# Feed-forward projection phase: keys scaled by ScalarE and GpSimd, half each, rotated tile in three buffers, turned one tile later

## The chip, the cores and the metric

The kernel runs on one core of one Trainium2 chip. The metric is the device time of one execution in microseconds (us). The core has five engines that each work through a queue of their own, in order: TensorE (PE for matmuls, PEld for its weight loads), VectorE (DVE), ScalarE (ACT), GpSimd (POOL) and SyncE (SP, which here only issues DMAs). Engines wait for one another by semaphores.

## The reference, cut to what matters

The model is x = x + A(norm x); x = x + F(norm x); x = x + B(norm x); x = x + F(norm x), on 2048 tokens of width 128. F is a two-layer feed-forward block with local attention, and it is applied twice, so its parts run four times. The part of F that the change touches is the projection to queries, keys and values with normalisation and rotation:

```python
h = shift_token(x)
qkv = h @ wqkv                      # 128 -> 3 x 512
q, k, v = split(qkv), each as 8 heads of 64
q = l2norm(q) * qs;  k = l2norm(k) * ksc      # over the 64 of a head
q = q * cos * scale + rotate_half(q) * sin * scale
k = k * cos / scale + rotate_half(k) * sin / scale
# then attention within windows of 64 and the block before, out projection, MLP
```

## The kernel before, in words

The whole model is one program of phases, each a block in which the engines start together and which ends when all are done. `ffn` (line 1345) runs, for each of two layers, `f_qkv_phase`, `f_band_phase` (attention) and `f_mlp_phase`. So the program has four projection phases, whose tiles are named f00q, f01q, f10q and f11q; all four have the same code.

`f_qkv_phase` (line 877) goes over 16 tiles of 128 tokens. What each engine does with tile t:

- PE: `turn_y` transposes the input tile (L926); `project` multiplies by the weights, q and k into psX (L932, two buffers), v into psV (L936); `turn_qk` transposes the rotated queries, 4 blocks (L943), and the scaled keys, 4 blocks (L947), into the one buffer psR.
- ACT: `take_y` copies the transposed input, shifted by a token, to hT (L868, L869, L874); `take_qkv` squares q and k into sq (L965) and keeps v (L967); `keep` copies both halves of psR into the long tensors QT and KT (L971, L973).
- DVE: `sums` adds the squares per head (L983, 16 sums a row); `rotate` multiplies psX by the cosine and sine tables (L995, L996, L997) and adds the parts into rot, 128x1024 (L1000); `scale_k` multiplies the key half of rot, 8 heads of 64, by the reciprocal norm of each head into kn, 128x512 (L1006). The queries' norms are applied later, in the attention.
- POOL: `norms` clips the sums (L916) and raises them to the power -1/2 into rn (L918); `tables` multiplies the tile's tables by the learnt scales into tabw (L911).

The order on each engine is written out by `pipeline` (line 54): at step i it calls every stage for tile i minus the stage's lag, in the order of the list. Here all steps are unrolled. PE: turn_y 1, project 2, turn_qk 4. ACT: take_y 1, take_qkv 2, keep 4. DVE: sums 2, rotate 2, scale_k 3. POOL: norms 3, tables 1. So DVE's queue reads sums(t), rotate(t), scale_k(t-1), sums(t+1), and PE's reads turn_y(t+2), project(t+1), turn_qk(t-1), turn_y(t+3).

Waits that matter: `project(t)` needs the parts of rotate(t-2) done, since psX has two buffers. `rotate` needs the tile's table and, for L1000, that tile t-2 has been turned, since rot has two buffers. `turn_qk(t)` needs rot(t), kn(t) and that ACT has kept tile t-1. `tables(t)` needs the parts of rotate(t-2). L911 and L916 to L918 are on POOL, whose queue issues no DMA in this phase; SP only issues the loads of later weights at the phase's start (L902).

Of the kernel before, what the change touches and what calls it, by code (L numbers as in the profile page):

```python
# [15 lines left out]
ACT = mybir.ActivationFunctionType  # L16
ALU = mybir.AluOpType
AX = mybir.AxisListType

P = 128  # L20
D = 128
S = 2048
NT = S // P
# [5 lines left out]
F_HEADS, F_HD, F_INNER, F_DEPTH = 8, 64, 512, 2  # L29
# [7 lines left out]
def wait(eng, sem, n, base=0):  # L37

    if isinstance(n, int) and n <= 0:
        return  # L40
    eng.wait_ge(sem, n + base)
# [42 lines left out]
class Space:  # L84
# [11 lines left out]
    def sem(self, name):  # L96

        return LAUNCH.ctx.enter_context(self.nc.semaphore(f"{self.prefix}_{name}"))
# [7 lines left out]
def bc(ap, axis, n):  # L106

    ap = ap.unsqueeze(axis)
    shape = list(ap.shape)
    shape[axis] = n  # L110
    return ap.broadcast_to(shape)
# [707 lines left out]
class QkvSems:  # L819


    def __init__(self, sem):
        self.yT_done = sem("yT_done")
        self.hT_ready = sem("hT_ready")
        self.qkv_done = sem("qkv_done")
        self.qk_done = sem("qk_done")
        self.v_ready = sem("v_ready")
        self.sq_ready = sem("sq_ready")
        self.ss_done = sem("ss_done")
        self.rot_part = sem("rot_part")  # L830
        self.rot_done = sem("rot_done")
        self.tab_ready = sem("tab_ready")
        self.ss_clipped = sem("ss_clipped")
        self.rn_done = sem("rn_done")
        self.k_scaled = sem("k_scaled")
        self.turned = sem("turned")
        self.q_kept = sem("q_kept")
        self.k_kept = sem("k_kept")
        self.padded = sem("padded")
# [37 lines left out]
def f_qkv_phase(nc, prefix, g, k, run, loads, loaded):  # L877


    base = run * NT  # L880
    with ExitStack() as ctx:
        m = Space(nc, ctx, prefix)
# [4 lines left out]
        tabw = m.sb("tabw", [P, 2, 4, F_HD])  # L887
        part_c = m.sb("part_c", [P, 2 * F_INNER])
        part_s = m.sb("part_s", [P, 2 * F_INNER])
        rot = m.sb("rot", [P, 2, 2 * F_INNER])  # L890
        kn = m.sb("kn", [P, 2, F_INNER])
        psT = m.ps("psT", [P, BANK])
        psX = m.ps("psX", [P, 2, 2, BANK])
# [1 line left out]
        psR = m.ps("psR", [P, 2, BANK])  # L895
        block = ctx.enter_context(nc.Block())
        H2 = F_HD // 2

        @block.sync
        def _(sp):  # L900
# [3 lines left out]
        @block.gpsimd  # L904
        def _(pool):
            pool.memset(g.KT[:, :, 0:HALO_F], 0.0)
            pool.memset(g.V[:, 0, :], 0.0).then_inc(k.padded, 1)

            def tables(t, s):
                wait(pool, k.rot_part, 3 * (t - 1), 3 * base)  # L910
                pool.tensor_tensor(tabw[:, s], g.tab[:, t], g.sc4[:], ALU.mult).then_inc(k.tab_ready, 1)  # L911

            def norms(t, s):
                pool.wait_ge(k.ss_done, t + 1 + base)
                wait(pool, k.rn_done, t, base)
                pool.tensor_scalar(ssc[:], ss[:, s, :], 1e-24, None, ALU.max).then_inc(k.ss_clipped, 1)  # L916
                pool.wait_ge(k.ss_clipped, t + 1 + base)
                pool.tensor_tensor(g.rn[:, t, :], ssc[:], bc(g.mhalf[:, 0], 1, 2 * F_HEADS), ALU.pow).then_inc(k.rn_done, 1)  # L918

            pipeline(pool, NT, [(norms, 3), (tables, 1)], tail=NT)  # L920

        @block.tensor
        def _(pe):
            def turn_y(t, s):
                wait(pe, k.hT_ready, 3 * t, 3 * base)
                pe.transpose(psT[:, 0:P], g.y[:, t, :], g.ident[:]).then_inc(k.yT_done, 1)  # L926

            def project(t, s):
                pe.wait_ge(k.hT_ready, 3 * t + 3 + 3 * base)
                wait(pe, k.rot_part, 3 * (t - 1), 3 * base)  # L930
                for c in range(2):
                    last = pe.matmul(psX[:, s, c, :], hT[:, s, 0:P], g.wqkv[:, c * BANK:(c + 1) * BANK],  # L932
                                     start=True, stop=True)
                last.then_inc(k.qk_done, 1)
                wait(pe, k.v_ready, t, base)
                pe.matmul(psV[:], hT[:, s, 0:P], g.wqkv[:, 2 * BANK:3 * BANK], start=True, stop=True)\  # L936
                  .then_inc(k.qkv_done, 1)

            def turn_qk(t, s):
                pe.wait_ge(k.rot_done, t + 1 + base)  # L940
                wait(pe, k.q_kept, t, base)
                for j in range(4):
                    pe.transpose(psR[:, 0, j * P:(j + 1) * P], rot[:, s, j * P:(j + 1) * P], g.ident[:])  # L943
                pe.wait_ge(k.k_scaled, t + 1 + base)
                wait(pe, k.k_kept, t, base)
                for j in range(4):
                    last = pe.transpose(psR[:, 1, j * P:(j + 1) * P], kn[:, s, j * P:(j + 1) * P], g.ident[:])  # L947
                last.then_inc(k.turned, 1)

            pipeline(pe, NT, [(turn_y, 1), (project, 2), (turn_qk, 4)], tail=NT)  # L950
            pe.wait_ge(loaded, 16 * len(loads) + 16 * len(loads) * run)

        @block.scalar
        def _(act):
            act.wait_ge(k.padded, 1 + run)

            def take_y(t, s):
                act.wait_ge(k.yT_done, t + 1 + base)
                wait(act, k.qkv_done, t - 1, base)
                shifted_copy(act, hT, psT, s, t, g.zcol, k.hT_ready, base)  # L960

            def take_qkv(t, s):
                act.wait_ge(k.qk_done, t + 1 + base)
                wait(act, k.ss_done, t - 1, base)
                act.activation(sq[:, s, :].rearrange("p (a n) -> p a n", a=2), psX[:, s], ACT.Square).then_inc(k.sq_ready, 1)  # L965
                act.wait_ge(k.qkv_done, t + 1 + base)
                act.copy(g.V[:, t + 1, :], psV[:]).then_inc(k.v_ready, 1)  # L967

            def keep(t, s):
                act.wait_ge(k.turned, t + 1 + base)  # L970
                act.copy(g.QT[:, :, t * P:(t + 1) * P], psR[:, 0, :].rearrange("p (c n) -> p c n", c=4))\  # L971
                   .then_inc(k.q_kept, 1)
                act.copy(g.KT[:, :, t * P + HALO_F:(t + 1) * P + HALO_F], psR[:, 1, :].rearrange("p (c n) -> p c n", c=4))\  # L973
                   .then_inc(k.k_kept, 1)

            pipeline(act, NT, [(take_y, 1), (take_qkv, 2), (keep, 4)], tail=NT)

        @block.vector
        def _(dve):
            def sums(t, s):  # L980
                dve.wait_ge(k.sq_ready, t + 1 + base)
                wait(dve, k.ss_clipped, t - 1, base)
                dve.tensor_reduce(ss[:, s, :], sq[:, s, :].rearrange("p (h d) -> p h d", d=F_HD),  # L983
                                  axis=AX.X, op=ALU.add).then_inc(k.ss_done, 1)

            def rotate(t, s):
                r4 = psX[:, s].rearrange("p a (h d) -> p a h d", h=F_HEADS)
                c4 = part_c[:].rearrange("p (a h d) -> p a h d", a=2, h=F_HEADS)
                s4 = part_s[:].rearrange("p (a h d) -> p a h d", a=2, h=F_HEADS)
                cos = bc(tabw[:, s, 0:2, :], 2, F_HEADS)  # L990
                sin = bc(tabw[:, s, 2:4, :], 2, F_HEADS)
                dve.wait_ge(k.sq_ready, t + 1 + base)
                dve.wait_ge(k.tab_ready, t + 1 + base)
                wait(dve, k.rot_done, t, base)
                dve.tensor_tensor(c4, r4, cos, ALU.mult).then_inc(k.rot_part, 1)  # L995
                dve.tensor_tensor(s4[:, :, :, 0:H2], r4[:, :, :, H2:], sin[:, :, :, 0:H2], ALU.mult).then_inc(k.rot_part, 1)  # L996
                dve.tensor_tensor(s4[:, :, :, H2:], r4[:, :, :, 0:H2], sin[:, :, :, H2:], ALU.mult).then_inc(k.rot_part, 1)  # L997
                dve.wait_ge(k.rot_part, 3 * t + 3 + 3 * base)
                wait(dve, k.turned, t - 1, base)
                dve.tensor_tensor(rot[:, s, :], part_c[:], part_s[:], ALU.add).then_inc(k.rot_done, 1)  # L1000

            def scale_k(t, s):
                dve.wait_ge(k.rn_done, t + 1 + base)
                dve.wait_ge(k.rot_done, t + 1 + base)
                wait(dve, k.turned, t - 1, base)
                dve.tensor_tensor(kn[:, s, :].rearrange("p (h d) -> p h d", h=F_HEADS),  # L1006
                                  rot[:, s, F_INNER:].rearrange("p (h d) -> p h d", h=F_HEADS),
                                  bc(g.rn[:, t, F_HEADS:], 2, F_HD), ALU.mult).then_inc(k.k_scaled, 1)

            pipeline(dve, NT, [(sums, 2), (rotate, 2), (scale_k, 3)], tail=NT)  # L1010


class BlockSems:
# [841 lines left out]
```

## Time and profile before

| what | us |
|---|---|
| median of 3 runs | 2757.38 (2754.68 to 2758.07) |
| the profiled execution, its own time | 2756.85 |
| its span in the trace | 2755.1 |
| busy in the span: PE, DVE, POOL, ACT | 2372.6, 1715.3, 1486.4, 1391.0 |
| the four projection phases, from their first instructions to the next phase's first work | 103.4, 103.3, 103.1, 103.0 |

The busy shares are means over very different phases: in the longest one, the second attention, PE is busy nearly all the time; in the projection phases DVE is. A phase's time is read in the phase. To read it: the groups by line put together the instructions of one line of the code with their count and busy time; the timeline gives each instruction's start and duration, and in brackets the time its engine sat idle before it and what ended that; the view by stretches gives each engine's busy time between two moments, with the granted clock of TensorE.

### The profile page before, as it was taken

To read this page: it belongs to the slowest core of one execution; us is meant where nothing else is said; L and a number is where in the kernel's file an instruction comes from. 1 tells how busy PE (TensorE), PEld (TensorE's weight loads), DVE (VectorE), ACT (ScalarE), POOL (GpSimd) and SP (SyncE) were. 2 spreads that over 40 slices of the span, in tenths; PEclk is the share of its full clock that TensorE was granted. 3 is DMA by queue.
4 is the path that set the end of the run, shared out by engine and by line. 5 is a ranking of instruction groups with operands and counts; after the bars stand their busy time and mean duration, and the time that the engine had idled before them with its cause. 6 is when DMAs were issued, how large, how long until landed. Compare 5 with 4: busy or idle time off the path is not lost. (4 is left out here: it accounts for less than half of the span.)

```text
span 2755.1 us, 49686 instructions
## 1 busy us (share of the span) xinstructions
PE 2372.6 (86%) x19160; PEld 1309.7 (48%) x19160; DVE 1715.3 (62%) x2425; ACT 1391.0 (50%) x3120; POOL 1486.4 (54%) x870
## 2 busy tenths in 40 slices
PE   3676478876976999999999999999999957887697
PEld 2454236744863444444444444444444423774486
DVE  6655795587565555556555655556556359558755
ACT  3553257754952444444444444444444435775595
POOL 3000260154021888888888888888888956015402
PEclk9786699998985999999999999999999989899898
DMA  2100002100200000000000000000000000210021
GB/s 75 41 4 2 26 0 52 27 13 20 45 27 9 1 1 1 1 1 1 1 1 1 1 1 1 1 1 1 1 1 1 1 26 1 52 27 13 20 44 30
DMA packets 37696, 39.16 MB, mean 14 GB/s; under 512 B 14724, under 2 KB 26136, under 8 KB 37464
## 3 DMA queue, kind: packets, MB, share of 16 engines
q1 hardware_dynamic: 37464, 35.98, 5.3%
q8 instruction: 156, 2.56, 0.4%
q14 instruction: 76, 0.62, 0.1%
HBM read 15.52 MB, written 1.05 MB: 6 GB/s over the span
## 5 line engine op out<-in xcount | busy, mean ns | idle before, releaser
L1516 POOL TENSOR_TENSOR bh_acc<-bh_acc,bh_pt 128x1024 f32<-128x1024 f32 x448 | 1057.4, 2360 | 164.3 <-ACT bh_pt L1734 115.1
L1654 DVE TENSOR_REDUCE bh_mx<-bh_psM 128x2 f32<-128x1024 f32 x512 | 625.7, 1222 | 466.4 <-PE bh_psM L1546 466.4
L1734 ACT ACTIVATE bh_pt<-bh_psS 128x1024 f32<-128x1024 f32 x512 | 524.2, 1024 | 596.1 <-PE bh_psS L1564 577.6
L1561 PE MATMUL bh_psS<-bh_qT,bh_kT 64*128 64x512 f32 x2048 | 525.4, 591 | 0.0
L1576 PE MATMUL bh_psO<-bh_pt,bh_v 128*64 128x512 f32 x2048 | 495.7, 605 | 0.0
L1564 PE MATMUL bh_psS<-bh_row,bh_sel 64*128 64x512 f32 x1024 | 408.1, 792 | 0.0
L1546 PE MATMUL bh_psM<-bh_kr,bh_qr 64*128 64x512 f32 x1024 | 236.2, 456 | 14.9 <-DVE bh_mx L1654 13.3
L1576 PEld LDWEIGHTS bh_psO<-bh_pt,bh_v 128*64 128x64 f32 x2048 | 124.3, 136 | 241.5 <-issue 152.7
L1561 PEld LDWEIGHTS bh_psS<-bh_qT,bh_kT 64*128 64x128 f32 x2048 | 193.8, 186 | 88.8 <-issue 62.4
L1546 PEld LDWEIGHTS bh_psM<-bh_kr,bh_qr 64*128 64x128 f32 x1024 | 99.8, 189 | 244.5 <-issue 240.0
L1667 DVE RECIPROCAL bh_psW<-bh_psW 128x128 f32<-128x128 f32 x128 | 121.6, 954 | 87.0 <-PE bh_psW L1587 87.0
L1564 PEld LDWEIGHTS bh_psS<-bh_row,bh_sel 64*128 64x128 f32 x1024 | 97.6, 186 | 123.0 <-issue 123.0
L203 POOL TENSOR_SCALAR f0n_var<-f0n_var 128x4 f32<-128x4 f32 x4 | 1.5, 378 | 228.9 <-DVE f0n_var L188 228.9
L1512 POOL TENSOR_TENSOR bh_acc<-bh_pt 128x1024 f32<-128x1024 f32 x32 | 75.1, 2348 | 87.8 <-ACT bh_pt L1734 87.8
L591 ACT ACTIVATE aw_probs<-aw_biased,aw_nb 128x96 f32<-128x96 f32 x256 | 73.0, 365 | 10.8 <-DVE aw_nb L553 10.8
L494 PE MATMUL aw_psT<-g_ident,aw_probs 128*96 128x128 f32 x256 | 53.6, 368 | 27.5 <-ACT aw_pts L597 25.7
L1249 POOL TENSOR_SCALAR f10m_vare<-f10m_mv 128x1 f32<-128x1 f32 x16 | 3.5, 222 | 129.4 <-DVE f10m_mv L1319 129.4
L1249 POOL TENSOR_SCALAR f11m_vare<-f11m_mv 128x1 f32<-128x1 f32 x16 | 3.6, 223 | 129.3 <-DVE f11m_mv L1319 129.3
L1249 POOL TENSOR_SCALAR f01m_vare<-f01m_mv 128x1 f32<-128x1 f32 x16 | 3.6, 222 | 128.8 <-DVE f01m_mv L1319 128.8
L1249 POOL TENSOR_SCALAR f00m_vare<-f00m_mv 128x1 f32<-128x1 f32 x16 | 3.6, 222 | 127.5 <-DVE f00m_mv L1319 127.5
L1680 DVE TENSOR_TENSOR g_x<-g_x,bh_psW 128x512 f32<-128x512 f32 x32 | 22.0, 688 | 63.8 <-PE bh_psW L1594 63.8
L1190 ACT ACTIVATE f10b_probs<-f10b_psS,f10b_nb,f_rn 128x128 f32<-128x128 f32 x128 | 56.7, 471 | 5.5 <-DVE f10b_nb L1149 5.5
(467 smaller groups left out, 4477.3 us busy)
## 6 DMA issues: line engine op xcount, KB each, us to landing
f_wqkv<-in_wqkv SPq DMA_DIRECT2D x6, 768.0 KB, 4.1
f00b_vs<-f_V SPq DMA_DIRECT2D x32, 128.0 KB, 2.4
f01b_vs<-f_V SPq DMA_DIRECT2D x32, 128.0 KB, 2.3
f10b_vs<-f_V SPq DMA_DIRECT2D x32, 128.0 KB, 2.4
f11b_vs<-f_V SPq DMA_DIRECT2D x32, 128.0 KB, 2.4
g_tab<-in_tables SPq DMA_DIRECT2D x1, 2048.0 KB, 9.2
f_w<-in_w SPq DMA_DIRECT2D x4, 341.0 KB
a_v<-a_v SPq DMA_DIRECT2D x8, 144.0 KB, 2.8
```

The source lines that it names most:

```text
L494: last = pe.transpose(psT[0:N, q % 2, j * P:(j + 1) * P], probs[:, t % 2, 4 * q + j, :], g.ident[:])
L591: last = act.activation(probs[:, t % 2, h, :], biased[:, t % 2, h, :], ACT.Exp, bias=nb[:, t % 2, h:h + 1])
L1190: last = act.activation(probs[:, u % 2, h, :], psS[:, u % 2, h % 2, h // 2 * P:(h // 2 + 1) * P], ACT.Exp, bias=nb[:, u % 2, h:h + 1], sca ...
L1512: pool.tensor_tensor(acc[:, j % 2], pt[:, (n - 1) % RING], pt[:, n % RING], ALU.add)\
L1516: pool.tensor_tensor(acc[:, j % 2], acc[:, j % 2], pt[:, n % RING], ALU.add).then_inc(k.summed, 1)
L1546: last = pe.matmul(psM[:, h, :], qr[half[h], j % 3, q * P:(q + 1) * P], kr[half[h], group(j) % 2, c * BANK:(c + 1) * BANK], start=True, st ...
L1561: pe.matmul(psS[:, 2 * (n % 2) + h, :], kT[half[h], group(j) % 2, kt * P:(kt + 1) * P], qT[half[h], j % 3, :], start=True, stop=False)
L1564: last = pe.matmul(psS[:, 2 * (n % 2) + h, :], sel[half[h], :], row[half[h], j % 2, :], start=False, stop=True)
L1576: last = pe.matmul(psO[half[h], :], v[:, kt, gr * B_HD:(gr + 1) * B_HD], pt[:, n % RING, h, :], start=kt == 0, stop=kt == KEYS - 1)
L1654: dve.tensor_reduce(mx[:, j % 2, q, :, c], psM[:], axis=AX.X, op=ALU.max).then_inc(k.topped, 1)
L1667: dve.reciprocal(psW[:, cut], psW[:, cut]).then_inc(k.inverted, 1)
L1734: act.activation(pt[:, n % RING], psS[:, 2 * (n % 2):2 * (n % 2) + 2, :], ACT.Exp).then_inc(k.exped, 1)
```

## The change

The one DVE instruction L1006 is taken out. Its work is split by heads. Heads 0 to 3 are scaled by ACT in a new stage `scale_low`, four activations of 128x64 (Identity, with the head's reciprocal norm as a per-row scale and a zero column as bias), at lag 4, between `take_qkv` and `keep`. Heads 4 to 7 are scaled by POOL in a new stage `scale_high`, one tensor_tensor multiply of 128x256, at lag 3 between `norms` and `tables`. rot gets three buffers instead of two, so L1000 now waits for tile t-3 to have been turned. `turn_qk` and `keep` go from lag 4 to lag 5. The semaphore k_scaled becomes k_low and k_high, and PE waits for both. `scale_low` and `scale_high` each wait for rn(t), rot(t) and tile t-2 turned (kn keeps two buffers).

```diff
--- before.py
+++ after.py
@@ -832,7 +832,8 @@
         self.tab_ready = sem("tab_ready")
         self.ss_clipped = sem("ss_clipped")
         self.rn_done = sem("rn_done")
-        self.k_scaled = sem("k_scaled")
+        self.k_low = sem("k_low")
+        self.k_high = sem("k_high")
         self.turned = sem("turned")
         self.q_kept = sem("q_kept")
         self.k_kept = sem("k_kept")
@@ -887,7 +888,7 @@
         tabw = m.sb("tabw", [P, 2, 4, F_HD])
         part_c = m.sb("part_c", [P, 2 * F_INNER])
         part_s = m.sb("part_s", [P, 2 * F_INNER])
-        rot = m.sb("rot", [P, 2, 2 * F_INNER])
+        rot = m.sb("rot", [P, 3, 2 * F_INNER])
         kn = m.sb("kn", [P, 2, F_INNER])
         psT = m.ps("psT", [P, BANK])
         psX = m.ps("psX", [P, 2, 2, BANK])
@@ -895,6 +896,8 @@
         psR = m.ps("psR", [P, 2, BANK])
         block = ctx.enter_context(nc.Block())
         H2 = F_HD // 2
+        LOW = F_HEADS // 2
+        CUT = LOW * F_HD
 
         @block.sync
         def _(sp):
@@ -917,7 +920,15 @@
                 pool.wait_ge(k.ss_clipped, t + 1 + base)
                 pool.tensor_tensor(g.rn[:, t, :], ssc[:], bc(g.mhalf[:, 0], 1, 2 * F_HEADS), ALU.pow).then_inc(k.rn_done, 1)
 
-            pipeline(pool, NT, [(norms, 3), (tables, 1)], tail=NT)
+            def scale_high(t, s):
+                wait(pool, k.rn_done, t + 1, base)
+                wait(pool, k.rot_done, t + 1, base)
+                wait(pool, k.turned, t - 1, base)
+                pool.tensor_tensor(kn[:, s, CUT:].rearrange("p (h d) -> p h d", d=F_HD),
+                                   rot[:, t % 3, F_INNER + CUT:].rearrange("p (h d) -> p h d", d=F_HD),
+                                   bc(g.rn[:, t, F_HEADS + LOW:], 2, F_HD), ALU.mult).then_inc(k.k_high, 1)
+
+            pipeline(pool, NT, [(norms, 3), (scale_high, 3), (tables, 1)], tail=NT)
 
         @block.tensor
         def _(pe):
@@ -940,14 +951,15 @@
                 pe.wait_ge(k.rot_done, t + 1 + base)
                 wait(pe, k.q_kept, t, base)
                 for j in range(4):
-                    pe.transpose(psR[:, 0, j * P:(j + 1) * P], rot[:, s, j * P:(j + 1) * P], g.ident[:])
-                pe.wait_ge(k.k_scaled, t + 1 + base)
+                    pe.transpose(psR[:, 0, j * P:(j + 1) * P], rot[:, t % 3, j * P:(j + 1) * P], g.ident[:])
+                pe.wait_ge(k.k_low, t + 1 + base)
+                pe.wait_ge(k.k_high, t + 1 + base)
                 wait(pe, k.k_kept, t, base)
                 for j in range(4):
                     last = pe.transpose(psR[:, 1, j * P:(j + 1) * P], kn[:, s, j * P:(j + 1) * P], g.ident[:])
                 last.then_inc(k.turned, 1)
 
-            pipeline(pe, NT, [(turn_y, 1), (project, 2), (turn_qk, 4)], tail=NT)
+            pipeline(pe, NT, [(turn_y, 1), (project, 2), (turn_qk, 5)], tail=NT)
             pe.wait_ge(loaded, 16 * len(loads) + 16 * len(loads) * run)
 
         @block.scalar
@@ -973,7 +985,18 @@
                 act.copy(g.KT[:, :, t * P + HALO_F:(t + 1) * P + HALO_F], psR[:, 1, :].rearrange("p (c n) -> p c n", c=4))\
                    .then_inc(k.k_kept, 1)
 
-            pipeline(act, NT, [(take_y, 1), (take_qkv, 2), (keep, 4)], tail=NT)
+            def scale_low(t, s):
+                act.wait_ge(k.rn_done, t + 1 + base)
+                act.wait_ge(k.rot_done, t + 1 + base)
+                wait(act, k.turned, t - 1, base)
+                for h in range(LOW):
+                    cut = slice(h * F_HD, (h + 1) * F_HD)
+                    last = act.activation(kn[:, s, cut], rot[:, t % 3, F_INNER + h * F_HD:F_INNER + (h + 1) * F_HD],
+                                          ACT.Identity, bias=g.zcol[:, 0:1],
+                                          scale=g.rn[:, t, F_HEADS + h:F_HEADS + h + 1])
+                last.then_inc(k.k_low, 1)
+
+            pipeline(act, NT, [(take_y, 1), (take_qkv, 2), (scale_low, 4), (keep, 5)], tail=NT)
 
         @block.vector
         def _(dve):
@@ -996,18 +1019,10 @@
                 dve.tensor_tensor(s4[:, :, :, 0:H2], r4[:, :, :, H2:], sin[:, :, :, 0:H2], ALU.mult).then_inc(k.rot_part, 1)
                 dve.tensor_tensor(s4[:, :, :, H2:], r4[:, :, :, 0:H2], sin[:, :, :, H2:], ALU.mult).then_inc(k.rot_part, 1)
                 dve.wait_ge(k.rot_part, 3 * t + 3 + 3 * base)
-                wait(dve, k.turned, t - 1, base)
-                dve.tensor_tensor(rot[:, s, :], part_c[:], part_s[:], ALU.add).then_inc(k.rot_done, 1)
-
-            def scale_k(t, s):
-                dve.wait_ge(k.rn_done, t + 1 + base)
-                dve.wait_ge(k.rot_done, t + 1 + base)
-                wait(dve, k.turned, t - 1, base)
-                dve.tensor_tensor(kn[:, s, :].rearrange("p (h d) -> p h d", h=F_HEADS),
-                                  rot[:, s, F_INNER:].rearrange("p (h d) -> p h d", h=F_HEADS),
-                                  bc(g.rn[:, t, F_HEADS:], 2, F_HD), ALU.mult).then_inc(k.k_scaled, 1)
-
-            pipeline(dve, NT, [(sums, 2), (rotate, 2), (scale_k, 3)], tail=NT)
+                wait(dve, k.turned, t - 2, base)
+                dve.tensor_tensor(rot[:, t % 3, :], part_c[:], part_s[:], ALU.add).then_inc(k.rot_done, 1)
+
+            pipeline(dve, NT, [(sums, 2), (rotate, 2)], tail=NT)
 
 
 class BlockSems:
```

## Rows read from the trace of the kernel before

**Rows 1.** By stretches, first and last projection phase: us, busy (count), PEclk, DMA

```profile
322.00:425.40 103.40, 72.50 (x240) 38.42 (x240) 91.59 (x96) 49.79 (x112) 64.47 (x50) 0.86 0.03 9
2497.50:2600.50 103.00, 69.34 (x240) 37.43 (x239) 91.51 (x96) 49.54 (x113) 64.44 (x50) 0.89 0.03 9
```

**Rows 2.** Timeline, DVE, a middle tile (start us, duration us, engine, line)

```profile
368.54 1.21 DVE L983 TENSOR_REDUCE f00q_ss<-f00q_sq 128x16 f32<-128x1024 f32 x1
...
372.11 1.23 DVE L1000 TENSOR_TENSOR f00q_rot<-f00q_part_c,f00q_part_s 128x1024 f32<-128x1024 f32 x1
...
373.25 1.22 DVE L1006 TENSOR_TENSOR f00q_kn<-f00q_rot,f_rn 128x512 f32<-128x512 f32 x1
...
374.40 1.21 DVE L983 TENSOR_REDUCE f00q_ss<-f00q_sq 128x16 f32<-128x1024 f32 x1
```

**Rows 3.** By stretches: one tile, PE, PEld, DVE, ACT, POOL as in rows 1

```profile
362.70:368.54 5.84, 3.78 (x15) 2.06 (x15) 5.81 (x7) 3.07 (x7) 4.00 (x3) 1.00 0.00 0
```

**Rows 4.** Timeline, PE: the keys' turn after its wait

```profile
380.38 0.66 PE L947 MATMUL f00q_psR<-g_ident,f00q_kn 128*128 128x128 f32 x4 [2.07 <-DVE f00q_kn L1006]
```

**Rows 5.** Timeline, DVE, the first two tiles, no keys scaled between them

```profile
328.61 1.22 DVE L983 TENSOR_REDUCE f00q_ss<-f00q_sq 128x16 f32<-128x1024 f32 x1 [6.89 <-ACT f00q_sq L965]
...
333.33 1.21 DVE L983 TENSOR_REDUCE f00q_ss<-f00q_sq 128x16 f32<-128x1024 f32 x1
```

**Rows 6.** Timeline, the end of the first projection phase

```profile
414.19 0.68 DVE L1006 TENSOR_TENSOR f00q_kn<-f00q_rot,f_rn 128x512 f32<-128x512 f32 x1
...
418.36 1.23 DVE L1000 TENSOR_TENSOR f00q_rot<-f00q_part_c,f00q_part_s 128x1024 f32<-128x1024 f32 x1
...
421.39 0.58 ACT L971 COPY f_QT<-f00q_psR 128x512 f32<-128x512 f32 x1 [4.70 <-PE f00q_psR L947]
...
425.48 0.23 DVE L1170 CAST f00b_identr<-g_ident 128x128 fp32r<-128x128 f32 x1 [4.69 <-PEq L881]
```

**Rows 7.** Timeline, POOL: two tables alone, then one middle tile

```profile
322.74 1.40 POOL L911 TENSOR_TENSOR f00q_tabw<-g_tab,f_sc 128x256 f32<-128x256 f32 x2
...
363.99 0.25 POOL L916 TENSOR_SCALAR f00q_ssc<-f00q_ss 128x16 f32<-128x16 f32 x1 [1.77 <-DVE f00q_ss L983]
...
364.33 2.92 POOL L918 TENSOR_TENSOR f_rn<-f00q_ssc,g_mhalf 128x16 f32<-128x16 f32 x1
...
367.22 0.85 POOL L911 TENSOR_TENSOR f00q_tabw<-g_tab,f_sc 128x256 f32<-128x256 f32 x1
```

**Rows 8.** By line: shortest/median/longest ns, DVE's adds and POOL's tables

```profile
L1000 DVE TENSOR_TENSOR f00q_rot<-f00q_part_c,f00q_part_s x16: 1224/1226/1226, 332.2 to 418.4; 128x1024 f32<-128x1024 f32 x16
...
L911 POOL TENSOR_TENSOR f00q_tabw<-g_tab,f_sc x16: 722/852/858, 322.7 to 408.2; 128x256 f32<-128x256 f32 x16
```

**Rows 9.** Timeline, second attention: DVE adds from PSUM and SBUF beside POOL

```profile
960.71 4.86 POOL L1516 TENSOR_TENSOR bh_acc<-bh_acc,bh_pt 128x1024 f32<-128x1024 f32 x2
...
963.28 0.69 DVE L1680 TENSOR_TENSOR g_x<-g_x,bh_psW 128x512 f32<-128x512 f32 x1 [1.72 <-PE bh_psW L1594]
```

**Rows 10.** Timeline, ACT: activations of 128x96 from SBUF, one per-row operand

```profile
99.88 3.29 ACT L591 ACTIVATE aw_probs<-aw_biased,aw_nb 128x96 f32<-128x96 f32 x12
```

**Rows 11.** Timeline, ACT: two per-row operands (L389), then one

```profile
68.12 2.77 ACT L389 ACTIVATE a_qm<-ap_psQ,ap_shift,ap_gain 128x512 f32<-128x512 f32 x4
...
70.77 0.70 ACT L393 ACTIVATE a_klocT<-ap_psQ,a_cols 128x512 f32<-128x512 f32 x1
...
71.34 0.70 ACT L397 ACTIVATE ap_qb<-ap_psQ,a_cols 128x512 f32<-128x512 f32 x1
```

**Rows 12.** Groups by line, ACT, MLP phases: Identity, and GELU's table loads

```profile
L1301 ACT ACTIVATE f01m_hnT<-f01m_psC,f_lnc 128x128 f32<-128x128 f32 x16 | 7.3, 458 | 0.8 <-PE f01m_psC L1270 0.5
...
L1308 ACT ACT_TABLE_LOAD x4 | 5.1, 1283 | 0.1
```

**Rows 13.** Timeline, PE: a tile's q and k products at the low clock

```profile
340.43 3.62 PE L932 MATMUL f00q_psX<-f_wqkv,f00q_hT 128*128 128x512 f32 x4
```

**Rows 14.** By stretches: 2.9 us around it, columns as in rows 1

```profile
340.20:343.10 2.90, 2.90 (x7) 1.35 (x6) 2.87 (x5) 1.57 (x5) 2.55 (x2) 0.50 0.00 0
```

## The prediction

> **What bounds the kernel now.** I read the engines' busy time by stretches first. Four stretches of 103 us are the projection phases that the change touches; the first and the last stand in [rows 1]. DVE works 91.5 us of each, PE 69 to 73, POOL 64, ACT 50. The 12 us in which DVE is idle are the start and the end of a phase. In between, the timeline of DVE [rows 2] shows no gap: from one tile's L983 to the next is 374.40 - 368.54 = 5.86 us, and the six instructions follow one another. In one such tile PE is busy 3.78 us, ACT 3.07, POOL 4.00, DVE 5.81 of 5.84 [rows 3]; what the others wait for is DVE, as PE does before it turns the keys, 2.07 us [rows 4]. So in the middle of a phase an instruction taken from DVE's queue shortens the tile, until another engine's queue is as long.
>
> **L1006 leaves DVE.** It occupies 374.40 - 373.25 = 1.15 us a tile [rows 2]. The trace has a tile without it: between the first two L983 no keys are scaled yet, and the distance is 333.33 - 328.61 = 4.72 us [rows 5]. From the first L983 to the end of tile 15's L1000 is 418.36 + 1.23 - 328.61 = 90.98 us now [rows 5, 6]. Without L1006 it is 15 x 4.72 plus one L983 to the end of its L1000, 372.11 + 1.23 - 368.54 = 4.80 [rows 2], in all 75.60. Gain: 15.38 us a phase, if no other engine takes longer than 4.72 a tile.
>
> **POOL, scale_high.** Its tile now: L916 to L918 0.34 us, L918 2.92, then the table [rows 7]. scale_high must wait for L918's result; L916's result takes 364.33 - 363.99 - 0.25 = 0.09 to reach L918, so I count 3.01. A multiply of 128x256 is not shown with this operand pattern, but L911 has the same size: two of them alone take 1.40, so 0.72 each with the next 0.68 after [rows 7, 8]. One full tile of POOL: 0.34 + 3.01 + 0.68 + 0.68 = 4.71, or 4.79 with 0.72 each. That is level with DVE. The order: rn is ready at 1.30 + 0.34 + 2.92 = 4.56 after the tile's L983 begins (1.30 is the 363.99 of L916 [rows 7] less the 362.70 at which that tile's stretch begins [rows 3]), but L1000 ends at 4.80, so scale_high starts at about 4.87, the table follows, and POOL is free at 6.27, that is 1.55 into the next tile, 0.25 later than today. Nobody waits for that: the table is for two tiles on, and PE turns the keys a tile later. Bounds of scale_high: 0.68 below, and above half of an add four times as wide, 4.86 / 2 / 2 = 1.22 [rows 9]. I take 0.72, the row of its own size and operation.
>
> Contention. L1006 took 0.68 us in the one tile where POOL had no table left to make [rows 6] and 1.22 beside a table [rows 2]; a table takes 0.72 alone and 0.85 where it starts under an L1000 [rows 7, 8]. So these slow each other. L1000 itself is 1.224 to 1.226 in all 16 tiles [rows 8], although L918 is still running when it begins. After the change scale_high and the table start behind L1000's end and last 1.4 us, beside L983 and L995. L995 reads PSUM and SBUF; such a DVE add took 0.69 in the middle of a POOL add [rows 9], against 0.68 for L1006 of the same size alone [rows 6]. So I cost this at nothing. The cover is POOL's lag: it ends when POOL falls 3.57 - 1.47 = 2.1 us behind (372.11 - 368.54 is 3.57, where L1000 starts [rows 2]), and then L1000 would lose up to 1.22 - 0.68 = 0.54 a tile.
>
> The Trainium skill, "SBUF — State Buffer", section "Who interferes with whom", says that a VectorE instruction with two SBUF inputs and a GpSimd instruction that reads SBUF exclude each other, the first one holding the ports for its whole length. For L1006 beside a table this trace agrees (1.22 against 0.68); for L1000 beside L918 it does not (never over 1.226). By the rule, a POOL queue that runs late would hold L1000 with each of its multiplies, and the tile would be 4.72 + 0.54 = 5.26: a case of rival 1. The "GPSIMD Engine Reference", section "Engine selection", of the Trainium skill sends elementwise work to VectorE, GpSimd being about twice as slow with two inputs. The trace agrees: 0.72 for 256 columns there, 0.68 for 512 on DVE. By it the half would stay on DVE, at 4.72 + 0.34 = 5.06 a tile.
>
> **ACT, scale_low.** Four activations of 128x64 from SBUF with two per-row operands. Twelve of 128x96 from SBUF with one such operand take 3.29, so 0.27 each [rows 10]. A second operand costs (70.77 - 68.12) / 4 - (71.34 - 70.77) = 0.66 - 0.57 = 0.09 [rows 11]; 32 columns less give 0.03 back, since 512 columns and 128 with the same two operands differ by about 0.3 us [rows 11, 12]. So 0.33 each, 1.33 a tile. ACT: 3.07 + 1.33 = 4.40, under 4.72. Bounds: 0.27 and 0.46, the whole duration of an Identity of 128x128 without overlap [rows 12]; the latter gives 4.90, over DVE by 0.18. Behind scale_low in ACT's queue stand `keep`, `take_y` and the next squares, for which DVE waits; with 0.3 us to spare per tile these are not late. A table load is not due: in the MLP phases Identity alternates with GELU for 64 tiles and there are 4 loads [rows 12].
>
> **PE and the third buffer.** turn_qk at lag 5 waits for keys scaled a tile ago, so the 2.07 us wait [rows 4] goes. What remains of PE's tile is 3.78 us of work in 4.72. It is next to wait for L997, through psX. The third buffer lets L1000 run while the tile two before is still to be turned: without it that turn, which ends some 4 us after project's start, would leave L1000 only 4.72 - 4 = 0.7 us of cover. kn keeps two buffers, and scale_high(t) waits for tile t-2's turn. That one runs in PE's queue behind project(t+1), which starts with tile t-1's L1000; its end is some 4 us later, and scale_high(t) starts 4.72 + 1.25 = 6 us after the same moment. Covered by 2 us at full clock.
>
> **The end of a phase.** Now 425.48 - 419.59 = 5.89 from the last L1000's end to the next phase [rows 6]. After: scale_low(15) starts 0.08 behind L1000 and holds ACT for 1.33; only then comes tile 14's L971 (0.58), which ends 1.99 behind. From that L971's end to the next phase is 425.48 - 421.97 = 3.51 today [rows 6], and what lies in it, tile 15's turn and keep, is unchanged: 5.50. Gain 0.39.
>
> **The sum.** 15.38 + 0.39 = 15.77 a phase, four phases: 63.1. The profiled execution took 2756.85 (span 2755.1), 0.5 under the median of the runs shown: 2756.85 - 63.1 = 2693.8, say 2694.
>
> **Rivals.**
>
> 1. POOL or ACT becomes the bound. At 0.85 for both POOL multiplies its tile is 5.05, at 1.22 for scale_high 5.27. POOL's clip of tile 1 then begins near 335.0 to 335.4 (328.61 + 4.80 + 0.07 and the two multiplies), 13 tiles on at 400.7 or 403.9, tile 15's 4.35 or 4.57 after that (no table), rn(15) 3.3 later, and 5.5 us of scale_low, L971 and end: 413.8 or 417.2, where my forecast has 328.61 + 75.60 + 5.50 = 409.7. Four phases: 16 to 30 us more, 2710 to 2724. Where POOL's lag passes 2.1 us, DVE pays as well, 4.72 + 0.54 = 5.26 a tile, no more than POOL's own 5.27. ACT at 0.46 costs 0.18 x 13 x 4 = 9 us: 2703. For it: three queues at 4.4 to 4.8 leave little room. Against: nothing new in kind, only sizes.
>
> 2. Slower than before: PE's clock. Products of a tile took 3.62 us in a stretch at granted clock 0.50, the lower level [rows 13, 14], about double. If PE stayed there its tile would be near 2 x 3.78 = 7.5, longer than today's 5.86: 15 x (7.5 - 4.72) = 42 us a phase over the forecast, 2860. It decides against the change where over (5.86 - 3.78) / (7.5 - 3.78) = 56% of the tiles run so. Against: the mean granted clock is 0.86 to 0.89 with a 2 us wait in every tile [rows 1, 4], and waits get shorter.
>
> 3. The change doesn't do what it says: an in-order wait (scale_high or L1000 for the turn) takes L1006's place and tiles stay near 5.86: 2750 to 2760. Against: the 2 us of cover above.
>
> **How the numbers follow.** Forecast 0.65, 2688 to 2700 (lower end: the last turn at full clock and POOL at 4.71). Rival 1 0.25, up to 2724. Rival 2 0.05, rival 3 0.05. The range 2688 to 2724 holds the first two. A measurement of this kernel tells 0.2%, 5.5 us, from no change. Faster 0.92, same 0.03 (most of rival 3), slower 0.05.
>
> **What would show it.** DVE's L983 follow at 4.72 in the middle of a phase; L983 and L995 keep 1.21 and L1000 1.23; scale_high 0.72; scale_low 0.33 apart; no ACT table load in the phase; PE's granted clock near 1.00; phases of 87 to 88 us. Wrong: L1000 over 1.3, DVE waiting for ACT's squares or POOL's table, PE waiting for k_high, or the attention phases changing length.

## The result, and the profile after

The changed kernel takes 2695.01 us (median of 4 runs, 2694.04 to 2695.35) against 2756.76 for the kernel before on the same chip: a ratio of 0.9776, 95% interval 0.9759 to 0.9793. The forecast was 2694, the range 2688 to 2724. The profiled execution took 2694.04, with a span of 2692.3; the span of before was 2755.1, so 62.8 us less, where the sum said 63.1.

Timeline of the kernel after, DVE, one tile, from one L1006 (the sums, L983 of before) to the next; L1023 is the add (L1000 of before):

```profile
386.53 1.21 DVE L1006 TENSOR_REDUCE f00q_ss<-f00q_sq 128x16 f32<-128x1024 f32 x1
387.66 1.21 DVE L1018 TENSOR_TENSOR f00q_part_c<-f00q_psX,f00q_tabw 128x1024 f32<-128x1024 f32 x1
388.79 0.68 DVE L1019 TENSOR_TENSOR f00q_part_s<-f00q_psX,f00q_tabw 128x512 f32<-128x512 f32 x1
389.38 0.68 DVE L1020 TENSOR_TENSOR f00q_part_s<-f00q_psX,f00q_tabw 128x512 f32<-128x512 f32 x1
390.10 1.22 DVE L1023 TENSOR_TENSOR f00q_rot<-f00q_part_c,f00q_part_s 128x1024 f32<-128x1024 f32 x1
391.24 1.21 DVE L1006 TENSOR_REDUCE f00q_ss<-f00q_sq 128x16 f32<-128x1024 f32 x1
```

The tile is 391.24 - 386.53 = 4.71 us, where [rows 2] had 5.86; all 15 distances of the first phase are 4.71 or 4.72. DVE still has no gap. What POOL and ACT do meanwhile, in one tile (timeline, POOL, then ACT):

```profile
363.17 0.61 POOL L927 TENSOR_TENSOR f00q_kn<-f00q_rot,f_rn 128x256 f32<-128x256 f32 x1 [0.19 <-DVE f00q_rot L1023]
363.74 0.73 POOL L914 TENSOR_TENSOR f00q_tabw<-g_tab,f_sc 128x256 f32<-128x256 f32 x1
364.44 0.25 POOL L919 TENSOR_SCALAR f00q_ssc<-f00q_ss 128x16 f32<-128x16 f32 x1
364.78 2.92 POOL L921 TENSOR_TENSOR f_rn<-f00q_ssc,g_mhalf 128x16 f32<-128x16 f32 x1
...
365.44 1.43 ACT L994 ACTIVATE f00q_kn<-f00q_rot,g_zcol,f_rn 128x64 f32<-128x64 f32 x4
366.79 0.56 ACT L983 COPY f_QT<-f00q_psR 128x512 f32<-128x512 f32 x1
```

POOL's only idle time in the tile is 0.19 us, before L927, where it waits for DVE's add: its own work would fit in 4.71 - 0.19 = 4.52. ACT's four activations take 1.43. How full the engines are now, six tiles in the middle (by stretches, columns as in [rows 1]), and the four whole phases:

```profile
362.96:391.24 28.28, 22.66 (x91) 12.51 (x90) 28.07 (x31) 26.96 (x67) 26.65 (x25) 1.00 0.00 0
...
318.60:406.10 87.50, 64.34 (x240) 34.98 (x240) 74.96 (x80) 71.91 (x176) 71.93 (x66) 0.95 0.04 10
551.80:639.10 87.30, 63.78 (x240) 34.89 (x240) 74.98 (x80) 71.79 (x176) 71.95 (x66) 0.96 0.04 10
2216.70:2304.30 87.60, 64.32 (x240) 35.07 (x240) 74.98 (x80) 71.84 (x176) 71.93 (x66) 0.95 0.04 10
2449.90:2537.10 87.20, 63.66 (x240) 34.78 (x240) 75.00 (x81) 71.84 (x177) 71.92 (x66) 0.96 0.04 11
```

Per tile that is DVE 4.68, ACT 4.49, POOL 4.44, PE 3.78 of 4.71, with PE's clock granted in full. The phases are 16 us shorter than in [rows 1], DVE busy 75 instead of 91.5. The end of the first phase (timeline):

```profile
399.52 1.22 DVE L1023 TENSOR_TENSOR f00q_rot<-f00q_part_c,f00q_part_s 128x1024 f32<-128x1024 f32 x1
400.83 1.43 ACT L994 ACTIVATE f00q_kn<-f00q_rot,g_zcol,f_rn 128x64 f32<-128x64 f32 x4 [2.33 <-POOL f_rn L921]
402.17 0.56 ACT L983 COPY f_QT<-f00q_psR 128x512 f32<-128x512 f32 x1
...
402.88 0.97 PE L954 MATMUL f00q_psR<-g_ident,f00q_rot 128*128 128x128 f32 x4 [3.60 <-ACT f_QT L983]
...
404.74 0.58 ACT L983 COPY f_QT<-f00q_psR 128x512 f32<-128x512 f32 x1 [1.53 <-PE f00q_psR L959]
...
406.12 0.23 DVE L1185 CAST f00b_identr<-g_ident 128x128 fp32r<-128x128 f32 x1 [5.37 <-PEq L882]
```

From the last add's end, 400.74, to the next phase it is 5.38 us here (5.48 in the other three), against 5.89 in [rows 6].

### The profile page after: what moved, and what is told of

Same layout as the page of the kernel before. It is cut to its first block and busy times, and to the rows that moved or that the text cites. A ratio compares the mean times of both kernels' runs of the same rounds, so it can differ in the third digit from the quotient of the medians.

```text
span 2692.3 us, 50006 instructions
## 1 busy us (share of the span) xinstructions
PE 2350.3 (87%) x19160; PEld 1300.1 (48%) x19160; DVE 1648.8 (61%) x2361; ACT 1479.5 (55%) x3376; POOL 1516.3 (56%) x934
## 5 line engine op out<-in xcount | busy, mean ns | idle before, releaser
L1205 ACT ACTIVATE f00b_probs<-f00b_psS,f00b_nb,f_rn 128x128 f32<-128x128 f32 x128 | 56.7, 471 | 5.5 <-DVE f00b_nb L1164 5.5
```

Of the source, the lines that this page charges most:

```text
L1205: last = act.activation(probs[:, u % 2, h, :], psS[:, u % 2, h % 2, h // 2 * P:(h // 2 + 1) * P], ACT.Exp, bias=nb[:, u % 2, h:h + 1], sca ...
```

## The experiments

The changed kernel once more, for a second trace.

> The changed kernel once more, for a second trace. 2694 to 2696 us; the four projection phases the same within 0.5 us each, and the 3.4 us by which the first of them began earlier in the first trace, against the trace of before, may or may not be there: if it is not, it is no effect of the change.

2693.53 us, ratio 0.9783 (0.9769 to 0.9798), half a us under what I had put. First L1006 to last: 70.76, 70.75, 70.76, 70.75 us in the four phases, in the first trace 70.71 to 70.75. The first L1006 of the program is at 323.42 here, at 325.24 in the first trace, at 328.61 in [rows 5] and at 326.57 in e1_turn_only, behind the same code: when the first projection phase begins scatters by some us, and is no effect of the change. The phases themselves repeat to 0.2 us.

**Without the split: third buffer and later turn alone.** The edit, on the kernel before (shortened: the index t % 3 and the add's wait for tile t-3's turn go with it):

```diff
-        rot = m.sb("rot", [P, 2, 2 * F_INNER])
+        rot = m.sb("rot", [P, 3, 2 * F_INNER])
-            pipeline(pe, NT, [(turn_y, 1), (project, 2), (turn_qk, 4)], tail=NT)
+            pipeline(pe, NT, [(turn_y, 1), (project, 2), (turn_qk, 5)], tail=NT)
-            pipeline(act, NT, [(take_y, 1), (take_qkv, 2), (keep, 4)], tail=NT)
+            pipeline(act, NT, [(take_y, 1), (take_qkv, 2), (keep, 5)], tail=NT)
```

> The kernel before with the third buffer of the rotated tile and the turn and the keeping one tile later, but the keys still scaled on DVE. My theory (DVE's queue is the tile, the rest only makes room): the tile stays near 5.86 us and the time within 0.3% of before, 2750 to 2760 us, though PE's wait of 2 us before the keys' turn is gone. The rival (the later turn brings the gain, since PE no longer waits in every tile): 2695 to 2730 us.

2755.93 us, ratio 1.0001 (0.9991 to 1.0010). DVE's timeline:

```profile
366.39 1.21 DVE L983 TENSOR_REDUCE f00q_ss<-f00q_sq 128x16 f32<-128x1024 f32 x1
371.10 1.21 DVE L1006 TENSOR_TENSOR f00q_kn<-f00q_rot,f_rn 128x512 f32<-128x512 f32 x1
372.23 1.21 DVE L983 TENSOR_REDUCE f00q_ss<-f00q_sq 128x16 f32<-128x1024 f32 x1
```

The tile is 372.23 - 366.39 = 5.84. PE's wait for the scaled keys, 2.07 us a tile in [rows 4], is gone from PE's list of waits, and nothing is gained: PE waits for L997 instead, 19.7 us over the first phase where it had waited 22.7 for L1006. PE's largest wait in the phase cost nothing.

**All keys on POOL.** LOW = 0, no scale_low, one multiply of 128x512.

> As the changed kernel, but all 8 heads' keys are scaled on POOL in one multiply of 128x512, none on ACT. My theory (POOL was 0.19 us a tile from being the bound): its own tile goes from 4.52 to about 5.05 us (the multiply of 256 took 0.61, one of 512 about 1.15), POOL sets the tile, the time is 2705 to 2730 us, and once POOL lags, L1023 on DVE takes more than 1.23 us where it meets a POOL multiply. The rival (POOL's lag is absorbed by the tables' and the turn's lead): 2690 to 2700 us.

2728.3 us, ratio 0.9898 (0.9883 to 0.9914), at the upper end of what I expected. The distances of the sums are 4.72 for six tiles, then 4.99, 4.71 and 5.36 for the rest: POOL falls behind, the tables made two tiles ahead cover that for a while, and then DVE waits for them. Timeline, DVE and POOL:

```profile
355.57 4.01 POOL L921 TENSOR_TENSOR f_rn<-f00q_ssc,g_mhalf 128x16 f32<-128x16 f32 x1
355.57 1.22 DVE L1011 TENSOR_TENSOR f00q_rot<-f00q_part_c,f00q_part_s 128x1024 f32<-128x1024 f32 x1
...
359.66 1.04 POOL L927 TENSOR_TENSOR f00q_kn<-f00q_rot,f_rn 128x512 f32<-128x512 f32 x1
360.29 1.50 DVE L1011 TENSOR_TENSOR f00q_rot<-f00q_part_c,f00q_part_s 128x1024 f32<-128x1024 f32 x1
...
360.66 1.71 POOL L914 TENSOR_TENSOR f00q_tabw<-g_tab,f_sc 128x256 f32<-128x256 f32 x1
...
365.27 1.22 DVE L1011 TENSOR_TENSOR f00q_rot<-f00q_part_c,f00q_part_s 128x1024 f32<-128x1024 f32 x1
365.68 1.72 POOL L927 TENSOR_TENSOR f00q_kn<-f00q_rot,f_rn 128x512 f32<-128x512 f32 x1
...
368.17 1.22 DVE L1006 TENSOR_TENSOR f00q_part_c<-f00q_psX,f00q_tabw 128x1024 f32<-128x1024 f32 x1 [0.55 <-POOL f00q_tabw L914]
...
370.62 1.22 DVE L1011 TENSOR_TENSOR f00q_rot<-f00q_part_c,f00q_part_s 128x1024 f32<-128x1024 f32 x1
371.39 1.36 POOL L927 TENSOR_TENSOR f00q_kn<-f00q_rot,f_rn 128x512 f32<-128x512 f32 x1
372.71 0.72 POOL L914 TENSOR_TENSOR f00q_tabw<-g_tab,f_sc 128x256 f32<-128x256 f32 x1
373.42 0.24 POOL L919 TENSOR_SCALAR f00q_ssc<-f00q_ss 128x16 f32<-128x16 f32 x1
373.74 2.92 POOL L921 TENSOR_TENSOR f_rn<-f00q_ssc,g_mhalf 128x16 f32<-128x16 f32 x1
...
376.75 1.36 POOL L927 TENSOR_TENSOR f00q_kn<-f00q_rot,f_rn 128x512 f32<-128x512 f32 x1
```

Here L1011 is the add and L1006 the cosine multiply. The add holds up a POOL instruction that begins with it or inside it, and a POOL multiply holds up an add that begins inside it: the powers took 4.01 instead of 2.92 where they began together with the add, the multiply 1.72 instead of 1.04 where it began inside it, and the add 1.50 instead of 1.22 where it began inside the multiply. Each lost what the other had left to run, less 0.13 to 0.15 us: the powers 1.09 of 1.22, the multiply 0.68 of 0.81, the table 0.98 of 1.13, the add 0.28 of 0.41. In the steady state it is POOL that pays, every tile, but less: its multiply begins 0.45 us before the add's end and takes 1.36, 0.32 more than alone. POOL has no gap from one L927 to the next, 376.75 - 371.39 = 5.36, where it was 5.05 before the add and POOL first met; that is the tile.

**All keys on ACT.** LOW = F_HEADS, no scale_high, eight activations of 128x64.

> As the changed kernel, but all 8 heads' keys are scaled on ACT in eight activations of 128x64, none on POOL. My theory: ACT's tile is 3.07 + 8 x 0.33 = 5.7 us, over DVE's 4.72, so the gain is nearly gone: 2745 to 2765 us. The rival (ACT is off the path, its work hidden): 2690 to 2705 us.

2749.56 us, ratio 0.9982 (0.9972 to 0.9991). The tile is 4.72 for five distances and then 5.92. Timeline, ACT and DVE:

```profile
371.98 0.58 ACT L970 COPY f_V<-f00q_psV 128x512 f32<-128x512 f32 x1
372.58 2.76 ACT L985 ACTIVATE f00q_kn<-f00q_rot,g_zcol,f_rn 128x64 f32<-128x64 f32 x8
...
376.98 1.02 ACT L968 ACTIVATE f00q_sq<-f00q_psX 128x1024 f32<-128x1024 f32 x1
...
378.04 1.22 DVE L997 TENSOR_REDUCE f00q_ss<-f00q_sq 128x16 f32<-128x1024 f32 x1 [1.12 <-ACT f00q_sq L968]
```

DVE now waits 1.12 us in each tile for the squares that stand behind the scaling in ACT's queue. ACT itself waits for nothing: its instructions are busy for 5.82 us of the 5.92, and the rest is gaps of 0.02 to 0.03 between them. So neither engine takes all eight heads without setting the tile itself (5.36, 5.92), while half each fits. No other split was run. As an estimate from e2, e3 and the changed kernel, a fifth head would add 0.33 on ACT, 4.9 in all, over DVE's 4.71, but (1.04 - 0.61) / 4 = 0.11 on POOL, 4.63 in all, still under it.

**The split without the later turn.** turn_qk and keep at lag 4, the rest as changed.

> As the changed kernel, but turning and keeping at lag 4 as before, so that a tile's keys are scaled, turned and kept in one step. My theory: ACT then waits in every tile between scaling the keys and keeping them, for PE's turn of the keys, about 0.9 us; its tile of 4.40 becomes about 5.3 and sets the pace: 2720 to 2740 us. The rival (the later turn is not needed, 0.3 us of room is enough): 2693 to 2700 us.

2723.59 us, ratio 0.9882 (0.9867 to 0.9897): 29 us of the gain lost (34 by the four phases alone; in this trace the rest of the program is 3 us shorter, which is of the size of the scatter in e0_again). The tile is 5.53. Timeline, PE, ACT and DVE:

```profile
376.67 1.44 ACT L994 ACTIVATE f00q_kn<-f00q_rot,g_zcol,f_rn 128x64 f32<-128x64 f32 x4
...
378.16 0.66 PE L959 MATMUL f00q_psR<-g_ident,f00q_kn 128*128 128x128 f32 x4 [1.75 <-ACT f00q_kn L994]
...
378.85 0.59 ACT L983 COPY f_QT<-f00q_psR 128x512 f32<-128x512 f32 x1 [0.74 <-PE f00q_psR L959]
...
381.74 1.22 DVE L1006 TENSOR_REDUCE f00q_ss<-f00q_sq 128x16 f32<-128x1024 f32 x1 [0.73 <-ACT f00q_sq L977]
```

PE waits for ACT's scaling, ACT for PE's turn, and behind both stand the next projection and the next squares. The later turn that was worth nothing in e1 is worth 29 us here.

**Two buffers for the rotated tile again.** Shortened: the index goes back from t % 3 too.

```diff
-        rot = m.sb("rot", [P, 3, 2 * F_INNER])
+        rot = m.sb("rot", [P, 2, 2 * F_INNER])
-                wait(dve, k.turned, t - 2, base)
+                wait(dve, k.turned, t - 1, base)
```

> As the changed kernel, but the rotated tile has two buffers again, so L1023 waits for the turn of the tile two before. My theory: that turn ends about 0.9 us before L1023 starts, so the time is within 0.2% of the changed kernel, 2690 to 2700 us. The rival (the third buffer is what lets the tile run at 4.72): tiles over 4.9 us, 2705 us or more.

2693.46 us, ratio 0.9778 (0.9763 to 0.9793), tiles of 4.71 and 4.72. The turn ends in time, 368.00 + 0.60 = 368.60 against the add at 369.51 (timeline, DVE and PE):

```profile
368.00 0.60 PE L959 MATMUL f00q_psR<-g_ident,f00q_kn 128*128 128x128 f32 x4
369.51 1.23 DVE L1023 TENSOR_TENSOR f00q_rot<-f00q_part_c,f00q_part_s 128x1024 f32<-128x1024 f32 x1
```

The third buffer is not needed while PE runs at full clock, as it does here in all tiles that are turned in the middle of a phase (granted clock 1.00); no run shows it at the lower level.

**One sine multiply instead of two.**

```diff
-                dve.tensor_tensor(s4[:, :, :, 0:H2], r4[:, :, :, H2:], sin[:, :, :, 0:H2], ALU.mult).then_inc(k.rot_part, 1)
-                dve.tensor_tensor(s4[:, :, :, H2:], r4[:, :, :, 0:H2], sin[:, :, :, H2:], ALU.mult).then_inc(k.rot_part, 1)
+                r5 = psX[:, s].rearrange("p a (h e d) -> p (a h) e d", h=F_HEADS, e=2)
+                dve.tensor_tensor(part_s[:].rearrange("p (n e d) -> p n e d", e=2, d=H2),
+                                  r5[:, :, ::-1, :],
+                                  sin, ALU.mult).then_inc(k.rot_part, 2)
```

> As the changed kernel, but the two half multiplies by the sine (L1019, L1020) are one instruction that reads the two halves of each head in reverse order. My theory (DVE is still the bound, POOL next at 4.52 us and ACT at 4.40): DVE's tile goes from 4.72 to 4.72 - 0.60 - 0.70 + 1.14 = 4.56 us, 16 x 0.16 x 4 = 10 us, to 2685 us (2681 to 2689). The rivals: POOL or ACT is in truth the bound at 4.72: 2693 to 2697 us; reading backwards costs DVE more than two instructions: over 2697 us.

2688.48 us, ratio 0.9766 (0.9751 to 0.9780). Faster, at the slow end of what I expected; the interval overlaps that of e0_again, and the tiles tell it more sharply: 4.65 in all four phases, 69.8 us for 15. Timeline, DVE:

```profile
366.16 1.21 DVE L1018 TENSOR_TENSOR f00q_part_c<-f00q_psX,f00q_tabw 128x1024 f32<-128x1024 f32 x1
...
367.29 1.21 DVE L1020 TENSOR_TENSOR f00q_part_s<-f00q_psX,f00q_tabw 128x1024 f32<-128x1024 f32 x1
...
368.54 1.23 DVE L1025 TENSOR_TENSOR f00q_rot<-f00q_part_c,f00q_part_s 128x1024 f32<-128x1024 f32 x1
```

From L1018 to L1020 is 1.13, from L1020 to the add 1.25: the add needs L1020's result and cannot start under its end. I had put 1.14 there. So 0.60 + 0.72 became 1.25, not 1.14. That a shorter DVE queue makes a shorter tile shows that DVE was the bound at 4.71.

**No scaling at all**, the rotated keys turned as they are.

> As the changed kernel, but the keys are not scaled at all: PE turns the rotated tile's key half itself. My theory (the scaling on ACT and POOL is hidden but for the end of a phase): tiles stay at 4.72 us, and only the four activations ahead of the last tiles' copies go, 1.3 to 1.5 us a phase: 2688 to 2691 us. The rival (the scaling costs DVE time through the shared memory ports or late squares): tiles under 4.65 us, 2685 us or less.

2683.57 us, ratio 0.9751 (0.9735 to 0.9767). First to last sums: 70.75, 70.76, 70.76, 70.75 us, as in e0_again: in the middle of a phase the scaling costs nothing. From the last add to the next phase it is 3.43, 3.16, 3.44, 3.43 instead of 5.48: the scaling costs 2.1 us a phase there, more than the 1.3 to 1.5 that I expected. So the time is under my 2688 to 2691, where I had put the rival; but the rival's sign, shorter tiles, is not there.

**The last tile's keys on DVE.** DVE is idle by then; two multiplies of 128x256 behind its pipeline, the stages on ACT and POOL skip tile 15. The edit of e9_tail_only, shortened, with waits and operands in words:

```diff
+                if t == NT - 1:
+                    return
...
             pipeline(dve, NT, [(sums, 2), (rotate, 2)], tail=NT)
+            t = NT - 1
+            (waits for rn, rot and turned as in the stages)
+            for lo, hi, done in ((0, LOW, k.k_low), (LOW, F_HEADS, k.k_high)):
+                dve.tensor_tensor(kn heads lo to hi, rot, rn, ALU.mult).then_inc(done, 1)
```

> The changed kernel with only the last tile's keys scaled by DVE, the sine multiplies as they were. If the end of a phase is what the scaling on ACT still costs: 2686 to 2689 us, a tail of about 4 us and tiles of 4.72; if not, 2693 to 2696 us.

> The changed kernel with the two sine multiplies in one instruction (as e6_merged), and in each phase only the last tile's keys are scaled by DVE, which is idle by then, in two multiplies of 128x256, instead of by ACT and POOL; so ACT keeps tile 14 while the last norms are still being made. From the tails seen (5.48 us with the scaling on ACT, 3.43 with none): a tail of about 4 us, 1.4 to 1.9 us less a phase, 6 to 8 us in all against e6_merged's 2688: 2680 to 2683 us. The rival (the last turn waits for the norms on POOL, not for ACT, so the tail stays): 2687 to 2690 us.

e9_tail_only: 2683.34 us, ratio 0.9745 (0.9731 to 0.9758), under the 2686 to 2689 that I expected, as the ends are shorter than the 4 us that I had put. e8_tail, with the one sine multiply too: 2681.0 us, ratio 0.9727 (0.9714 to 0.9741), faster than the changed kernel (0.9776, 0.9759 to 0.9793). The ends of the phases are 3.47, 3.46, 3.00, 3.48 in e9. The 0.5 us by which the third is shorter goes with PE's clock: the last turn's two halves took 1.09 and 1.06 us in the first phase (granted clock 0.50, the lower level) and 0.65 and 0.63 in the third (1.00). Its timeline:

```profile
398.52 1.23 DVE L1027 TENSOR_TENSOR f00q_rot<-f00q_part_c,f00q_part_s 128x1024 f32<-128x1024 f32 x1
399.14 0.59 ACT L985 COPY f_QT<-f00q_psR 128x512 f32<-128x512 f32 x1 [1.64 <-PE f00q_psR L961]
...
399.84 0.76 DVE L1035 TENSOR_TENSOR f00q_kn<-f00q_rot,f_rn 128x256 f32<-128x256 f32 x2
399.87 1.09 PE L956 MATMUL f00q_psR<-g_ident,f00q_rot 128*128 128x128 f32 x4 [0.77 <-DVE f00q_rot L1027]
```

With no scaling ahead of it, ACT keeps tile 14 while DVE is still at the last add; PE then turns the last queries at once and the keys, 0.76 us of scaling, are ready when it gets to them. In the changed kernel both copies of tile 14 stood behind L994, which waited for the last norms, done at 400.51, and for the last add, done at 400.74, and began at 400.83.

## Why the prediction was right, point by point

- **L1006's 1.15 us a tile.** The tile without it was read from the phase's first two tiles, 4.72 [rows 5]; it came out at 4.71 to 4.73 fifteen times in each phase. First to last sums went from 86.18, 86.07, 86.05, 86.07 us to 70.71, 70.73, 70.75, 70.72: 15.3 to 15.5 a phase, where 15.38 was forecast. e1, with the third buffer and the later turn but with L1006 still on DVE, gains nothing (ratio 1.0001), so the gain of the middle is that of taking L1006 out.
- **scale_high.** Taken at 0.72 from L911's size; it takes 0.61, less than the table beside it with two full operands (0.73). POOL's own tile is 4.52 instead of 4.71 to 4.79. The size was off on the safe side, and here the forecast had some luck: at 4.79 POOL would have been over DVE's 4.72 by 0.07 a tile, some 4 us in all. That it had 0.19 to spare I had not foreseen.
- **The Trainium skill's rule on elementwise work** (GPSIMD Engine Reference, section Engine selection) would have left the half on DVE, at 5.06 a tile. Per element it is right here (0.61 for 256 columns, 0.68 for 512 on DVE), but an instruction on an engine with room costs nothing: e7's tiles are no shorter.
- **scale_low.** 0.33 each: four take 1.43, one 0.43, so (1.43 - 0.43) / 3 = 0.33. ACT's tile is 4.49 of 4.71, where I had 4.40, since I counted the last activation at 0.33 and not at its whole 0.43: still under DVE. With the gaps of 0.02 to 0.03 between its instructions it is about 4.6, so 0.1 to spare. No table load in the phase.
- **Contention at nothing.** The add stays at 1.22 to 1.23 and L1018 (L995 of before) at 1.21 to 1.22 beside the table; the tables went from 0.85 to 0.73, now that they no longer start under the add. The case that I priced, a late POOL, came in e2, and there one step was wrong: I let the add pay up to 0.54 a tile. It paid once a phase, 0.28; POOL paid 0.32 a tile. By the terms of the prediction POOL's tile with a multiply of 1.04 would have been 0.34 + 3.01 + 1.04 + 0.68 = 5.07; it was 5.05 until the two met and 5.36 from then on. The Trainium skill's rule (SBUF — State Buffer, Who interferes with whom), that the one to start first blocks the other, is borne out by e2 both ways, for all but the last 0.13 to 0.15 us. Not so for the powers: the add that begins while L918 or L921 runs is never slower than 1.23, only one that begins under a multiply. (The page calls this an exclusive lock; that it lasts "for the whole instruction" it says where it speaks of VectorE's two-port modes.) Two small slips in the prediction's working, on which no forecast time rests: 363.99 - 362.70 is 1.29, and POOL is free 1.55 into the next tile, not 1.47, so the cover is 2.0 us.
- **PE and the third buffer.** The later turn is needed (e4), as ACT's and PE's in-order waits would otherwise meet; the third buffer is not (e5). I had the cover of two buffers at 0.7 us; it is 0.9.
- **The end of a phase.** Forecast 5.50, measured 5.38 to 5.48. The order was as forecast: L994 began 0.09 behind the last add, and tile 14's first copy ended 1.99 behind it (402.17 + 0.56 - 400.74). I counted ACT's 1.33 us of scaling there as fixed. e9 shows that 2.0 to 2.5 us of the end were to be had, by letting DVE scale the last tile.
- **The sum.** 15.77 a phase forecast; from first sums to the next phase it is 96.87, 96.77, 96.74, 96.76 before and 80.88, 81.01, 81.03, 81.01 after: 16.0 and three times 15.7 to 15.8, in all 63.2, against 63.1. That the two agree to 0.1 is luck, as the runs of one kernel scatter by 1 to 3 us; that the tile came out within 0.02 and the end within 0.12 is not.
- **The rivals.** POOL or ACT as the bound did not come in, but they are 0.2 and 0.1 us a tile away. PE's granted clock went up, from 0.86 to 0.89 over a phase before to 0.95 to 0.96 after. No wait took L1006's place.

Left open: whether five heads on POOL and three on ACT would do as well, and why powers that already run hold up no add.

## What to carry to other kernels

Look for a tile that already runs without the instruction to be moved: the first or last round of a software pipeline often has one, and its distance is the price of all the others. Then fill the other queues one at a time, with waits and the order in mind: a wait that costs nothing where it stands (PE's 2 us here) is no gain to be had, and a lag that gains nothing by itself can be what makes a split possible. And look at the end of each phase on its own: what is hidden in the middle stands in the open there.

## What the runs showed of the hardware that I had not expected

- A POOL multiply with one operand repeated 64 times (rn) took 0.61 us for 128x256, one with two full operands 0.73.
- POOL instructions that begin with or under a DVE add of two SBUF operands are held up by what the add has left, less 0.13 to 0.15 us: 2.92 became 4.01, 1.04 became 1.72 or 1.36 (e2). The add is held up in the same way by a POOL multiply (1.22 became 1.50), but not by powers that already run (never over 1.23).
- A DVE multiply that reads PSUM with the halves of each head in reverse order ran at full rate, 1.21 us for 128x1024.
- A DVE instruction that needs the one before it starts 1.25 us after the start of a 1.21 us instruction, an independent one 1.13.
